# Graph hops: one comparison for five one-hot tiles, made two groups ahead

### What is the reference?

```python
h = maximum(layernorm(x), 0)
for _ in range(3):                                  # the hops
    h = segment_sum(h[src] * edge_weight[:, None], dst, 12500)
x = x + h
h = maximum(layernorm(x), 0)
z = concat([h[dst], h[src], edge_attr])             # the convolution
msg = sigmoid(z @ Wf + bf) * softplus(z @ Ws + bs)
x = x + relu((segment_sum(msg, dst) + h) @ Wm + bm)
```

### What was edited?

In the hops, the five comparisons of a group become one `tensor_tensor` over 5 x 128 elements per partition, with `iota` and `rel` both read from SBUF through broadcast views. It is issued ahead of the group's additions, for the group two ahead, and counts `pick_ready` up by five at once. At the start of a hop two groups are made instead of one. The index copy stays on VectorE, behind the additions. The convolution keeps `make_pick`.

```diff
+            def make_picks(g, s):
+
+                v.tensor_tensor(pick[:, s, :, :], iota[:, :].unsqueeze(1).to_broadcast([P, GROUP, P]),
+                                rel[:, bass.ds(g * GROUP, GROUP)].unsqueeze(2).to_broadcast([P, GROUP, P]),
+                                ALU.is_equal).then_inc(pick_ready, GROUP)
+
...
             def hop_step(hop, i, q):
                 g = i * GROUPS_IN_BODY + q
-
-                def ahead(j):
-                    if not isinstance(i, int) or g + 1 < GROUPS:
-                        make_pick(g + 1, (q + 1) % GROUPS_IN_BODY, j)
-
-                add_sums(hop * TILES + g * GROUP, load_bases(g), FEAT + 1, ps_sums[q % SLOTS], ahead)
+                ranks = load_bases(g)
+                if not isinstance(i, int) or g + 2 < GROUPS:
+                    make_picks(g + 2, (q + 2) % GROUPS_IN_BODY)
+                add_sums(hop * TILES + g * GROUP, ranks, FEAT + 1, ps_sums[q % SLOTS], lambda j: None)
                 next_indices(g * GROUP, q)
...
-                for j in range(GROUP):
-                    make_pick(0, 0, j)
+                for g in range(2):
+                    make_picks(g, g)
```

### Where does the old version spend its time?

The page is one execution under the profiler, slowest core; times in us unless marked ns, Lnnn a source line. Parts: engine busy times, 40 slices in busy tenths (PEclk is TensorE's granted clock), DMA queues, the critical chain, the costliest instruction groups (busy, mean ns, idle before and its releaser), DMA issues. The chain is left out here.

```text
span 21595.2 us, 269478 instructions
## 1 busy us (share of the span) xinstructions
PE 11177.2 (52%) x45873; PEld 7326.5 (34%) x45873; DVE 7602.1 (35%) x30551; ACT 4812.5 (22%) x14724; POOL 12161.9 (56%) x12870
## 2 busy tenths in 40 slices
PE   2333333334333333333333333334888888888888
PEld 1222222222222222222222222223666666666666
DVE  3333333333333333333333333334444444444444
ACT  1111111112111111112111111111333333333333
POOL 4666666665666666665666666665444444444443
PEclk6555555555555555555555555555555555555555
DMA  1111111111111111111111111112333333333332
GB/s 42 21 21 21 21 21 21 21 21 24 21 21 21 21 21 21 21 21 24 21 21 21 21 21 21 21 21 63 89 88 89 89 89 88 88 89 89 88 89 75
DMA packets 979727, 924.85 MB, mean 43 GB/s; under 512 B 339515, under 2 KB 755163, under 8 KB 978777
## 3 DMA queue, kind: packets, MB, share of 16 engines
q0 software_dynamic: 403424, 516.30, 11.2%
q1 hardware_dynamic: 575578, 401.28, 6.8%
q10 hardware_dynamic: 386, 4.43, 0.1%
HBM read 884.88 MB, written 36.07 MB: 43 GB/s over the span
## 5 line engine op out<-in xcount | busy, mean ns | idle before, releaser
L402 POOL DMA_INDIRECT gathered<-h_table,idx x9375 | 8962.4, 956 | 5703.9 <-DVE idx L894 2873.9
L667 PE MATMUL psum<-pick,msg 128*65 128x128 f32 x18750 | 5103.5, 433 | 9444.4 <-DVE pick L899 5393.8
L667 PEld LDWEIGHTS psum<-pick,msg 128*65 128x65 f32 x18750 | 2971.2, 210 | 11576.0 <-DVE pick L899 6563.0
L916 DVE TENSOR_TENSOR acc<-acc,psum 65x128 f32 (+1 forms) x12500 | 3530.4, 282 | 8445.4 <-issue 3639.8
L402 POOL DMA_INDIRECT gathered<-src_table,idx x3125 | 3002.4, 961 | 3377.7 <-DVE idx L894 2546.8
L899 DVE TENSOR_SCALAR pick<-iota,rel 128x128 f32<-128x128 f32 x12500 | 3641.4, 293 | 1193.3 <-issue 1113.2
L525 ACT COPY msg<-first_dst 128x5 f32 x1875 | 373.4, 199 | 11806.7 <-remote 4919.1
L529 ACT ACTIVATE msg<-gathered,w 128x64 f32<-128x64 f32 x9375 | 2447.0, 336 | 44.2 <-DMA gathered<-h_table,idx 38.8
L755 PE MATMUL psum<-w_edge,attr 32*128 32x128 f32 x6250 | 2356.8, 475 | 0.0
L753 PE MATMUL psum<-w,scratch 128*128 128x128 bf16 x9375 | 1483.8, 292 | 707.3 <-ACT scratch L582 689.2
L755 PEld LDWEIGHTS psum<-w_edge,attr 32*128 32x128 f32 x6250 | 1475.8, 292 | 570.8 <-issue 522.3
(11 more groups left out here) (117 smaller groups left out, 3002.6 us busy)
## 6 DMA issues: line engine op xcount, KB each, us to landing
w<-dst_by_rank SPq DMA_DIRECT2D x3125, 96.0 KB
gathered<-h_table,idx POOLq DMA_INDIRECT x9375
gathered<-src_table,idx POOLq DMA_INDIRECT x3125
attr<-attr_t SPq DMA_DIRECT2D x625, 80.0 KB
dst_by_rank<-first_dst SPq DMA_DIRECT2D x15, 672.0 KB
h_table<-h SPq DMA_DIRECT2D x42, 224.0 KB
h_table<-h SPq DMA_DIRECT2D x4, 1568.0 KB
src_table<-scratch SPq DMA_DIRECT2D x14, 448.0 KB
```

The costliest lines, as they stand in the source:

```text
L402: pool.indirect_dma_start(out=out_ap, out_offset=None, in_=table, in_offset=bass.IndirectOffsetOnAxis(ap=index, axis=0)).then_inc(done, 16)
L667: pe.matmul(ps_sums[q % SLOTS][0:FEAT + 1, j, :], msg[:, q % SLOTS, j, :], pick[:, q, j, :], start=True, stop=True).then_inc(sums_ready, 1)
L916: v.tensor_tensor(to, to, ps_sum[0:rows, j, :], ALU.add).then_inc(sums_added, 1)
```

### How long did it take before?

| | before |
|---|---|
| timed, median of 3 | 18897.49 us (18891.98 to 18903.69) |
| span of the profiled execution | 21595.2 us |
| GpSimd busy | 12161.9 us (56%) |
| TensorE busy | 11177.2 us (52%) |
| VectorE busy | 7602.1 us (35%) |
| ScalarE busy | 4812.5 us (22%) |
| granted TensorE clock, mean | 0.513 |

### What was expected?

GpSimd's gather issue, 9375 x 1.26 us, was taken to bound the hops. Span 21595.2 less 2873.9 us of index waits left 18721.3, 176 under the timed 18897.5; winning some of that gave 18,870 us, range 18,750 to 18,960.

### Faster or slower?

Change in run time: +0.4%.

| | before | after |
|---|---|---|
| timed, median | 18897.49 us | 18958.31 us (18942.76 to 18983.38, 3 runs) |
| ratio to before | 1 | 1.004, 95% interval [1.0025, 1.0055] |
| span of the profiled execution | 21595.2 us | 18981.6 us |

The change makes the kernel slower by about 61 us.

A forecast was written before the change was run, and what follows sets the result against it.

The forecast's parts named there:

- the gathers' issue bounds the hops: In the hops: GpSimd issues gathers 1.26 us apart, 6.3 us a group; VectorE's groups can follow in 3.3 us.
- the stops of 8 us in the first profile: TensorE, VectorE and ScalarE stop together for about 8 us; held mostly the profiler's, since timed runs are 2697.7 us shorter.
- up to 176 us of index waiting: Timed hops: at most some 176 us of waiting left beyond the gathers' issue, some of which may be won.
- 2873.9 us of its index waits: GpSimd's wait for index copies in the profiled hops; taken off the 21595.2 us span it leaves 18721.3 us.
- VectorE would save a quarter microsecond a group: In the hops: five comparisons of 293 ns become one of 0.82 us, saving VectorE about a quarter microsecond a group.
- the rival I had named: In the hops: a two-SBUF-input comparison blocks gathers for half its length, 0.77 ms, 19,670 us; given little, slower 0.15.
- gathers looked alike: In the hops: gathers of 0.95 us, 1.26 us apart, keep the same spacing while VectorE works and while it idles.
- the convolution's mean gather: Convolution, three two-SBUF-input operations of 0.49 us a group: gathers 961 ns against 956 in the hops, taken against blocking.

### Why was the prediction wrong in direction and right about the bound?

The forecast was 18,870 us, between 18,750 and 18,960, with a gain or no change as the likely outcomes and slower the least likely; measured were 18958.31 us, 61 us slower than before. That this lies inside the range, by under 2 us, is luck: nothing in the forecast's working led to that edge, and the time moved the other way by a mechanism that it had set aside.

**The cause.** Each hop is bound by GpSimd, which issues 3125 gathers one after another. A gather that starts while VectorE runs a comparison with all its inputs in SBUF is held back until the comparison is over, and no later gather makes that up. The new comparison of 0.83 us stood across a gather's start in 412 of 1875 groups and held it back by 0.32 us, 133 us in all. The five old ones did the same to 717 gathers, by under 0.1 us each, 55 us in all. The difference, 78 us, is to 2 us what the stretch from first to last gather is longer by (12112.5 against 12036.4 in an undisturbed profile of before). Both are of one execution each; the timed medians differ by 61 us, and the 15 us between the two are not explained. The counterproof: with `iota` read from PSUM and nothing else of the comparison changed, the changed kernel took 18838.0 us, the kernel before 18837.5, and neither had held-back gathers worth 1 us.

**That the gathers' issue bounds the hops** was right. In the profile after, ScalarE waits 8368.8 us for gathered data, and GpSimd's gaps are its own 0.30 us. The 3.3 us for a group of VectorE's, TensorE's and ScalarE's work stay far under the 6.3 us of its five gathers.

**That the stops of 8 us in the first profile were not in the timed runs** was right. Calling them the profiler's was not shown. A second profile of the same kernel had none, so they belonged to one execution; what set it off is open.

**That up to 176 us of index waiting were left, some of which a looser coupling might win,** was wrong. The 176 us were what stood between the timed 18,897 us and the 18,721 us that remained of the first profile's span without all 2873.9 us of its index waits. But a wait put down to the indices includes the ordinary 0.30 us gap ahead of a gather. Against an undisturbed profile, GpSimd's idle time before the hops' gathers was longer by 2670 us only (5703.9 against 3033.6), and taken off the span that leaves 18,925 us, already above the timed time: nothing was left over. What could be won, 38 to 59 us by the medians side by side, was held-back gathers, and it was won by the runs that kept comparisons off the gathers' starts or read `iota` from PSUM. Making comparisons two groups ahead won nothing that shows: 18856.9 us with it and 18846.3 us with one group, both with the fused comparison behind the first addition.

**That VectorE would save a quarter microsecond a group** was wrong, though the fused comparison took 827 ns, as put. The sum had five additions alone at 0.21 us apart. They are 0.42 us apart, with a comparison in each gap or without:

```profile
8039.39 1.95 DVE L922 TENSOR_TENSOR acc<-acc,psum 65x128 f32 x5 [2.99 <-PE psum L667]
```

So the old comparisons cost VectorE almost no time of their own. From the first addition to the end of the index copy a group took 2.25 us before and 2.04 after (medians, worked out from the traces), and the fused comparison's 0.83 us now stand ahead of that. It did not matter, since VectorE waits in every group: the kernel before with slower comparisons, 340 ns instead of 282, got faster.

**The step that failed** was the dismissal of the rival I had named, that a comparison with two SBUF inputs blocks the gathers. I gave it little for two reasons. The first was that gathers looked alike, 0.95 us, whether VectorE worked or idled; I had read only some fifty of 9375, in a disturbed execution in which the phase between the engines was another: its comparisons lengthened only 92 gathers, by 6 us in all. The second was that the convolution's mean gather was 961 ns against 956. Those 5 ns were the sign itself: in the trace of before, 108 of the convolution's 3125 gathers last over 980 ns, with 20 us of excess, and 102 of them start while one of the convolution's 0.49 us operations with two SBUF inputs runs. The mean hid them, and it says nothing of how often a 0.8 us operation would meet a gather in the hops. A third sign stood in VectorE's rows, and I had not read it as one. Of two equal comparisons in the same group one took half as long again:

```profile
8024.22 0.43 DVE L899 TENSOR_SCALAR pick<-iota,rel 128x128 f32<-128x128 f32 x1
...
8024.65 0.28 DVE L899 TENSOR_SCALAR pick<-iota,rel 128x128 f32<-128x128 f32 x1
```

In that profile 1120 of the hops' comparisons took over 350 ns; with `iota` in PSUM it was 1.

I had sized the rival as half the comparison's length in every group, 770 us: measured, it was 0.32 us in 22% of the groups. Rejecting 770 us did not reject 133.

The Trainium skill, in SBUF — State Buffer, section "Who interferes with whom", says that a VectorE instruction with two SBUF inputs contends with a GpSimd instruction that reads SBUF, and that one with at most one SBUF input outside the two-port modes does not. The pair of runs with `iota` in SBUF and in PSUM agrees: 395 of 395 against 0 of 49 in the same band. The section also says that `tensor_scalar` can take the shared ports in a two-port mode; the 55 us of the old comparisons, gone when their input was in PSUM, agree. It further tells of a probe in which `tensor_tensor` did not stall a DMA, and infers that generating descriptors needs the write side of the shared ports, which `tensor_tensor` does not take. Which part of the gather waited here no run shows; the measurement decides that a `tensor_tensor` with two SBUF inputs lengthened an indirect DMA's instruction on GpSimd, by up to 0.66 us.

### What carries over to other kernels?

When GpSimd's chain of DMA issues bounds a stage, look for VectorE operations that read two SBUF tensors, or small ones such as `tensor_scalar` from SBUF to SBUF, and ask where they fall against the starts of GpSimd's instructions; move one input to PSUM, or hang the operation behind something that is itself tied to a gather's arrival. Fusing small operations on an engine that waits anyway buys nothing by its shorter work; it changes where a longer piece stands. Here the same fused comparison made the kernel 51 us faster at a place between the gathers' starts and 61 us slower across them. And when a profiled span is far from the timed time, take a second profile before its waits are given a meaning, and judge interference by the whole distribution of the suspect instruction's durations, since a median of 955 ns hid all of it here.

### What did the runs show that I had not expected?

For the fused comparison only the start of a gather matters. Of the 1372 comparisons that began 30 to 650 ns behind a gather's start none took over 827 ns, and none lengthened that gather (two at a hop's start found it already held by the comparison just before). One that still runs more than 0.13 us after the next gather's start delays it. Where the two start almost together, who is first wins: a comparison that began 46 ns or more ahead of the gather kept the gather waiting, and one that began between 44 ns ahead and 30 ns behind waited itself, by up to 0.07 us.

The small comparisons, `tensor_scalar` with `iota` in SBUF, are held back by gathers too, and elsewhere: with five of them ahead of the additions, those that began 480 to 640 ns behind a gather's start took 0.38 to 0.49 us (medians of 40 ns bands) instead of 0.28. With `iota` in PSUM they took 341 ns wherever they began.

An identical instruction thus cost 133 us or 3 us by its place in the program: ahead of the additions the first group of each loop body put it 772 to 936 ns behind a gather (5th to 95th percentile), behind the first addition it came at 290 to 496 ns in all groups.

The excess fits a single sum, within 30 us. The timed median less the hops' gathers' busy time is 9868 us for the changed kernel, 9883 for before and 9880 to 9897 for the other five, while the time outside the hops' gathers varied by 72 us from one profiled execution to another (18851.7 less 12036.4 against 18866.4 less 11978.8). So a single span cannot rank these kernels, and the stretch between first and last gather can: the four kernels that keep clear of the gathers' starts, or read `iota` from PSUM, agree on it within 6 us.
